# Seam banks, earlier expert weights, experts by pairs, and two transposing transfers per unit in a two-layer transformer kernel

### What is the reference?

```python
h = _layernorm(x) * (1 + ca) + sa
x = x + ga * attn0(h)      # causal; q, k with position table; 16 heads of 128
h = _layernorm(x) * (1 + cb) + sb
x = x + gb * ffn0(h)       # below
# attn0
scores = einsum('bgqtd,bgksd->bgqts', q, k) / sqrt(D)
probs = softmax(where(causal, scores, -inf))
out = einsum('bgqts,bgksd->btgqd', probs, v).reshape(b, t, G*QPG*D) @ wo
# ffn0
probs = softmax(xt @ w_router); topk_p, topk_idx = top_k(probs, 4)
basis = silu(xt @ w_gate) * (xt @ w_up)              # 8 x 128
mix = p / (sum(p) + EPS)                             # p from the amplitudes
out = sum over the top 4 of coeff * (mix[e] @ basis) @ w_down
out += silu(xt @ shared_w_gate) * (xt @ shared_w_up) @ shared_w_down
...
```

### What does the change do?

Four things change together. (a) The group GT-3 = 13 is summed in bank 3 of psS and the group GT-1 = 15 in bank 1 of psT, where both 14 and 15 used psO before; the waits follow. (b) The loads and casts of the expert weights come earlier: steps 98, 102, 115, 118, 122 and 129 instead of 115, 116, 121, 122, 124 and 126, with other places in q_region. (c) The experts run by single pairs, one or two after every step from step 134, instead of five pairs after every third step. (d) p_hl holds the two halves of a unit apart, and each half is turned by a transfer of its own; the high one no longer waits for the low half.

```diff
-        p_hl = slot(1, 3).bitcast(BF16).rearrange("p (s j w n) -> p s j w n", s=NTURN, j=NT, w=2)
-        wgu_f = slot(6, 7).rearrange("p (k n) -> p k n", k=KE)
+        p_hl = slot(1, 3).bitcast(BF16).rearrange("p (s w j n) -> p s w j n", s=NTURN, j=NT, w=2)
+        wgu_f = slot(4, 5).rearrange("p (k n) -> p k n", k=KE)
...
-        wgu = slot(4, 6).bitcast(BF16).rearrange("p (w m k n) -> p w m k n", w=2, m=2, k=KE)
-        wsh = slot(6, 7)[:, 0:1024].bitcast(BF16).rearrange("p (w k n) -> p w k n", w=2, k=KE)
-        wdn = slot(6, 7)[:, 1024:1792].bitcast(BF16).rearrange("p (w k n) -> p w k n", w=2, k=3)
+        wgu = slot(5, 7).bitcast(BF16).rearrange("p (m w k n) -> p w m k n", w=2, m=2, k=KE)
+        wsh = slot(4, 5)[:, 0:1024].bitcast(BF16).rearrange("p (w k n) -> p w k n", w=2, k=KE)
+        wdn = slot(7, 8)[:, 0:768].bitcast(BF16).rearrange("p (w k n) -> p w k n", w=2, k=3)
...
             if G % 2 and G <= GT - 3:
-                return psS[:, 1, :]
-            return psT[:, 1, :] if G > GT and G % 2 else psO[:, :]
+                return psS[:, 3 if G == GT - 3 else 1, :]
+            return psT[:, 1, :] if G % 2 else psO[:, :]
...
         def pv_before(G):
 
-            if G % 2:
-                return G - 2 if G <= GT - 3 or G > GT + 1 else G - 1 if G < GT else -1
-            return G - 1 if G == GT else G - 2
+            return G - 2 if G not in (GT - 3, GT - 1) else -1
...
+        EXPERT_ORDER = [(t, j) for t in range(NT + 3) for j in range(5)]
+
         def expert_steps(st_):
 
-            return [(st_ - NU - 6) // 3] if NU + 6 <= st_ < NU + 20 and (st_ - NU - 6) % 3 == 0 else []
+            k = st_ - NU - 6
+            return EXPERT_ORDER[-(-3 * k // 2):-(-3 * (k + 1) // 2)] if k >= 0 else []
...
-        WSPLIT = [(NT - 1) * HQ + n_ for n_ in (3, 4, 9, 10, 12, 14)]
+        WSPLIT = [(NT - 2) * HQ + n_ for n_ in (2, 6, 19, 22, 26)] + [NU + 1]
...
                 sp.wait_ge(p_hi, u - UT + 1)
-                sp.wait_ge(p_lo, u - UT + 1)
                 sp.wait_ge(pv, G - 1)
-                sp.dma_start_transpose(
-                    pT[:, G % 2, 0:i + 1, :, h % QPG, :].rearrange("p j w n -> p (j w) n"),
-                    p_hl[:, u % NTURN, 0:i + 1, :, :].rearrange("p j w n -> p (j w n)")).then_inc(turned[u % NTURN], 16)
-                if u == 7 * HQ - 2:
-                    sp.wait_ge(scores, 7 * HQ)
+                for w_ in range(2):
+                    if w_:
+                        sp.wait_ge(p_lo, u - UT + 1)
+                    sp.dma_start_transpose(
+                        pT[:, G % 2, 0:i + 1, w_, h % QPG, :],
+                        p_hl[:, u % NTURN, w_, 0:i + 1, :].rearrange("p j n -> p (j n)")).then_inc(turned[u % NTURN], 16)
+                if u == 5 * HQ:
+                    sp.wait_ge(scores, 5 * HQ)
                     sp.dma_start(wgu_f, d["wg"].rearrange("(k p) n -> p k n", p=P)).then_inc(loaded["wgu"], 16)
-                if u == WSPLIT[1] - 1:
+                if u == WSPLIT[1] + 3:
                     sp.wait_ge(w_lo, 2)
                     sp.dma_start(wgu_f, d["wu"].rearrange("(k p) n -> p k n", p=P)).then_inc(loaded["wgu"], 16)
...
+            weights_low(5)
             tree_sum(0)
...
-                        act.wait_ge(turned[u % NTURN], 16 * ((u - UT) // NTURN))
-                    s.activation(p_hl[:, u % NTURN, 0:i + 1, 0, :],
+                        act.wait_ge(turned[u % NTURN], 32 * ((u - UT) // NTURN))
+                    s.activation(p_hl[:, u % NTURN, 0, 0:i + 1, :],
...
-            def experts0(t):
-                for j in range(5):
+            def experts0(t, j):
...
-                if G is not None and lag == (0 if G // NG == TURN - 1 else 1):
+                if G is not None and lag == (0 if G == GT - 3 else 1):
...
                     if u == UT:
+                        pe.wait_ge(oT_lo, GT - 4)
+                    if u == UT + 1:
                         pe.wait_ge(oT_lo, GT - 2)
-                    if u == UT + 1:
-                        pe.wait_ge(var_ready, NSPREAD + 1)
...
                             for turned_ in turned:
-                                pe.wait_ge(turned_, 16 * (G - GT + 1))
-                        if G == GT + 1:
-                            pe.wait_ge(pT_lo, chunk_end[UT - 1])
+                                pe.wait_ge(turned_, 32 * (G - GT + 1))
+                        if G == GT - 3:
+                            pe.wait_ge(var_ready, NSPREAD + 1)
```

More of the change, by code:

```diff
@@ L368, in build_program @@
         proj += [("q", h, n) for n in range(2) for h in range(HQ)]
+        EXPERT_ORDER = [(t, j) for t in range(NT + 3) for j in range(5)]
         def expert_steps(st_):
-            return [(st_ - NU - 6) // 3] if NU + 6 <= st_ < NU + 20 and (st_ - NU - 6) % 3 == 0 else []
+            k = st_ - NU - 6
+            return EXPERT_ORDER[-(-3 * k // 2):-(-3 * (k + 1) // 2)] if k >= 0 else []
         NSTEP = NU + 23
-        EXPERTS_LEFT = range(len([1 for n_ in range(NSTEP) if expert_steps(n_)]), NT + 3)
+        EXPERTS_LEFT = EXPERT_ORDER[sum(len(expert_steps(n_)) for n_ in range(NSTEP)):]
         def at(st_, first):
@@ L740, in weights_high @@
                     act.wait_ge(loaded["wgu"], 16 * (m + 1))
+                    act.wait_ge(scores, (NT - 2 + m) * HQ)
                     s.activation(wgu[:, 0, m, k, :], wgu_f[:, k, :], ACT.Copy).then_inc(w_hi, 1)
@@ L747, in weights_high @@
                     act.wait_ge(loaded["wdn"], 32)
+                    act.wait_ge(scores, NU)
                     s.activation(wdn[:, 0, 0, :], wdn_f[:, 0, :], ACT.Copy).then_inc(w_hi, 1)
@@ L809, in attention @@
                     s.activation(coeffT, norm_bank(i)[:, P:2 * P], ACT.Copy).then_inc(coT_ready, 1)
-            def experts0(t):
-                for j in range(5):
[L813 to L822, removed]
+            def experts0(t, j):
+                if t < NT:
+                    p = 5 * t + j
+                    act.wait_ge(pair_ps, p + 1)
+                    if p >= 4:
+                        act.wait_ge(pair_used, p - 3)
+                    s.activation(act0[:, p % 4, :], psS[:, p % 4, 0:256], ACT.Silu) \
+                        .then_inc(silu_ready, 1)
+                if j == 1 and 1 <= t <= NT:
+                    act.wait_ge(mix_T, t)
+                    s.activation(mcT[:, (t - 1) % 2, 0, :], psT[:, 0, 0:384], ACT.Copy).then_inc(mix_hi, 1)
+                if j < 4:
+                    return
                 if t >= 3:
@@ L860, in _ @@
                 attention(st_)
[L861 to L864, removed]
+                for t, j in expert_steps(st_):
+                    experts0(t, j)
+            for t, j in EXPERTS_LEFT:
+                experts0(t, j)
+                if j < 4:
+                    continue
                 for u in EARLY.get(t, []):
@@ L1126, in attention @@
                     if u >= UT + NTURN:
-                        dve.wait_ge(turned[u % NTURN], 16 * ((u - UT) // NTURN))
-                    v.scalar_tensor_tensor(out=p_hl[:, u % NTURN, 0:i + 1, 1, :],
+                        dve.wait_ge(turned[u % NTURN], 32 * ((u - UT) // NTURN))
+                    v.scalar_tensor_tensor(out=p_hl[:, u % NTURN, 1, 0:i + 1, :],
                                            in0=probs[:, u % 4, 0:(i + 1) * P].rearrange("p (j n) -> p j n", n=P),
-                                           scalar=rinv[:, u % 4:u % 4 + 1], in1=p_hl[:, u % NTURN, 0:i + 1, 0, :],
+                                           scalar=rinv[:, u % 4:u % 4 + 1], in1=p_hl[:, u % NTURN, 0, 0:i + 1, :],
                                            op0=ALU.mult, op1=ALU.subtract).then_inc(p_lo, 1)
@@ new lines, in experts0 @@
+                if t < NT:
+                    p = 5 * t + j
+                    if j == 3 and t in (5, 6, 7):
+                        queries_and_keys(t - 5)
+                    up = psS[:, p % 4, 256:512]
+                    dve.wait_ge(silu_ready, p + 1)
+                    if j == 0:
+                        dve.wait_ge(c_ready, t + 1)
+                        if t >= 2:
+                            dve.wait_ge(basis_sum, t - 1)
+                    if j < 4:
+                        for kk in (2 * j, 2 * j + 1):
+                            k = slice(kk % 2 * P, (kk % 2 + 1) * P)
+                            ins = v.scalar_tensor_tensor(
+                                out=basis[:, b, kk, :], in0=act0[:, p % 4, k], scalar=c_tok[:, t, kk:kk + 1],
+                                in1=up[:, k], op0=ALU.mult, op1=ALU.mult)
+                    else:
+                        if t >= 2:
+                            dve.wait_ge(mix_T, t - 1)
+                        ins = v.tensor_tensor(mcat[:, b, P:3 * P], act0[:, p % 4, :], up, ALU.mult)
+                    ins.then_inc(pair_used, 1)
@@ L1203, in experts0 @@
+                if j == 1 and t >= 3:
+                    xn_later(2 * NT + t - 3)
+                if j < 4:
+                    return
```

(79 more changed lines are left out.)

### What did one profiled run look like?

How to read it: one execution, slowest core, us unless ns; L and a number is a source line. 1 busy time by engine, 2 the same in 40 slices (tenths; PEclk the granted TensorE clock), 3 DMA queues, 4 the chain that set the end, 5 groups by cost and what they waited for, 6 DMA issues and landing times.

```text
span 739.7 us, 12006 instructions
## 1 busy us (share of the span) xinstructions
PE 585.9 (79%) x4251; PEld 374.7 (51%) x4296; DVE 509.7 (69%) x1154; ACT 371.5 (50%) x775; POOL 191.3 (26%) x191
## 2 busy tenths in 40 slices
PE   3866996888897888989989678859763746679997
PEld 1322443656554545545444356647633534557775
DVE  5766776778878699998998723464875525556664
ACT  2443434756767578778887622353333110564342
POOL 3033776434543000000031302242541200430000
PEclk9999997999999899999999999978975655789999
DMA  8400010000001577978999755400177770000000
GB/s 317 188 1 0 29 32 8 1 2 1 2 1 50 108 123 141 172 129 157 178 245 172 128 135 162 204 0 2 48 186 157 99 85 1 1 0 8 15 9 29
DMA packets 173276, 61.53 MB, mean 83 GB/s; under 512 B 161264, under 2 KB 168736, under 8 KB 172448
## 3 DMA queue, kind: packets, MB, share of 16 engines
q1 hardware_dynamic: 164768, 60.22, 36.6%
q10 hardware_dynamic: 8448, 0.53, 0.9%
HBM read 29.27 MB, written 4.19 MB: 45 GB/s over the span
## 4 chain that ended last, share of the span: by engine, by line
PE 44%; DVE 27%; ACT 9%; issue 7%; POOL 4%; DMA 4%; SPq 3%; DVEq 0%; ACTq 0%
PE psS L1453 24%; PE psO L1453 6%; PE psM L1453 5%; PE psT L1453 4%; DVE q_region L1128 2%; POOL q_region L581 2%; PE psT L1569 2%; PE psT L1870 1%; DVE negmax L1111 1%; DMA pt_region<-q_region 1%; DVE wkv_region L1146 1%; ACT wq_region L777 1%; SPq L520 1%; DVE xn L953 1%; DMA packed_heads<-v_region 1%
## 5 line engine op out<-in xcount | busy, mean ns | idle before, releaser
L1453 PE MATMUL psS<-k_region,q_region 128*128 128x512 bf16 (+5 forms) x889 | 170.1, 327 | 17.1 <-POOL q_region L581 5.3
L1453 PEld LDWEIGHTS psS<-k_region,q_region 128*128 128x128 bf16 x896 | 87.5, 102 | 71.3 <-issue 14.5
L777 ACT ACTIVATE wq_region<-psS,negmax 128x128 f32<-128x128 f32 (+7 forms) x128 | 94.9, 741 | 49.6 <-DVE negmax L1111 49.0
L1111 DVE TENSOR_REDUCE negmax<-psS 128x1 f32<-128x128 f32 (+7 forms) x128 | 96.6, 754 | 23.9 <-PE psS L1453 21.7
L1128 DVE SCALAR_TENSOR_TENSOR q_region<-wq_region,rinv,q_region 128x640 bf16<-128x640 f32 (+3 forms) x64 | 70.6, 1105 | 5.4 <-ACT q_region L787 5.2
L1453 PE MATMUL psS<-q_region 128*128 128x256 bf16 (+1 forms) x672 | 65.3, 252 | 2.4 <-issue 2.4
L787 ACT ACTIVATE q_region<-wq_region,rinv 128x640 bf16<-128x640 f32 (+3 forms) x64 | 62.8, 984 | 3.3 <-DMA pt_region<-q_region 3.3
L1453 PE MATMUL psO<-pt_region,v_region 128*128 128x512 bf16 x211 | 57.7, 384 | 5.3 <-DVE wkv_region L1146 4.7
L1453 PEld LDWEIGHTS psS<-q_region 128*128 128x128 bf16 x672 | 54.3, 101 | 10.7 <-issue 2.6
L618 POOL TENSOR_TENSOR wq_region<-wq_region,rinv 128x128 f32<-128x128 f32 (+3 forms) x64 | 46.1, 722 | 49.4 <-DVE rinv L1121 49.4
L588 POOL TENSOR_TENSOR rstd<-ve,mhalf 128x1 f32<-128x1 f32 x16 | 10.6, 666 | 158.3 <-DVE ve L1093 158.3
(11 more groups left out here) (244 smaller groups left out, 1128.7 us busy)
## 6 DMA issues: line engine op xcount, KB each, us to landing
q_region<-in_zeros SPq DMA_DIRECT2D x2, 2048.0 KB, 8.2
pt_region<-in_zeros SPq DMA_DIRECT2D x2, 2048.0 KB, 10.5
q_region<-in_wq SPq DMA_DIRECT2D x1, 2048.0 KB, 12.6
pt_region<-in_wo SPq DMA_DIRECT2D x4, 512.0 KB, 10.4
k_region<-in_w SPq DMA_DIRECT2D x2, 792.0 KB, 5.9
pt_region<-in_wmod SPq DMA_DIRECT2D x1, 1536.0 KB, 15.8
packed_heads<-wq_region SPq DMA_DIRECT2D x2, 768.0 KB, 3.9
q_region<-packed_heads SPq DMA_DIRECT2D x48, 32.0 KB, 2.5
```

Source lines behind the costliest of these rows:

```text
L777: s.activation(probs[:, u % 4, 0:w], psS[:, 2 * (u % 2):2 * (u % 2) + 2, :] .rearrange("p a n -> p (a n)")[:, 0:w], ACT.Exp, bias=negmax[: ...
L1111: v.tensor_reduce(negmax[:, u % 4:u % 4 + 1], psS[:, 2 * (u % 2):2 * (u % 2) + 2, :] .rearrange("p a n -> p (a n)")[:, 0:w], AX.X, ALU.max ...
L1453: return te.matmul(out_, lhsT=lhsT, rhs=rhs, start=start, stop=stop)
```

### How long did it take before?

| | before |
|---|---|
| median of 3 runs | 739.44 us (738.55 to 739.81) |
| profiled execution | 741.46 us, span 739.7 us |
| TensorE matmul busy | 585.9 us (79%) |
| VectorE busy | 509.7 us (69%) |
| ScalarE busy | 371.5 us (50%) |
| GpSimd busy | 191.3 us (26%) |
| bytes moved | 61.53 MB |

### What happened to the run time?

Faster: a run takes 1.5% less time than it did.

| | before | after |
|---|---|---|
| median | 739.0 us (738.39 to 739.81, 4 runs) | 728.29 us (724.67 to 730.64, 4 runs) |
| ratio, 95% interval | | 0.9853 (0.9817 to 0.989) |
| profiled execution, span | 741.46 us, 739.7 us | 730.64 us, 729.0 us |
| TensorE matmul busy | 585.9 us | 579.5 us |
| VectorE busy | 509.7 us | 510.3 us |

What follows compares the result with a forecast made beforehand. TensorE was taken to set the pace, so only its holes could be won: 739.4 - 3 - 2 - 1.5 - 3 + 1.5 = 731.4 us. Expected 731 us, range 721 to 748 us.

Steps and rivals of the forecast that it cites:

- The experts by pairs: TensorE's waits for xn, 3.7 us in one case, get a pair or two in every step; gain about 3 us.
- The seam: Ten microseconds from 234 us: a group's 4.7 us wait for psO goes; about 3 us of 5 won.
- the limit by VectorE: Ten microseconds from 234 us: VectorE is busy 7.84 and its work remains, so only about 3 us are won.
- The second issue: Two issues per unit take about 2.6 us of SyncE, barely fitting the 2.95 us between units; charged 1.5 us.
- The strongest way to the other side: Last tiles: each half costs 1.8 us, 32 units pay 0.65 us each, about 751 us; chance of slower 0.28.
- The last transfer: TensorE's 4.1 us wait for the last turned probabilities: high half starts before low is made; gain about 1.5 us.
- The weights: From 408 to 421 us TensorE idles 3.4 us during expert-weight casts; spreading them from tile six wins about 2 us.

### Why was the prediction right in its sum and wrong in its terms?

The main cause of the gain is the two changes that fill TensorE's holes: the experts by single pairs, worth 9.6 us alone (739.56 to 730.0 us), and the new banks at the seam, worth 5.8 us alone (739.56 to 733.8 us). The two transfers per unit work against them: with them put back to one, and all else as changed, the kernel takes 722.8 instead of 728.3 us. The prediction said 731 us, 8 us below the start, and 728.3 was measured; but the two main gains were forecast too small by a factor of two to three, the cost by a factor of four to six, and that these errors largely cancelled was luck.

**The experts by pairs: forecast 3 us, measured 9.6.** Kind of mechanism right, size wrong, and read from the wrong row. The forecast took as its measure one wait of 3.7 us for xn, the normed tokens; that wait ends some 27 us before the first pair's silu, and with the pairs alone it is still 3.7 us. What the pairs filled are waits further on: 3.5 and 2.0 us for xn and 1.7 us for oT between the first pair and pair 30, 7.2 us in all, are gone. In that stretch TensorE's busy time fell by another 3.4 us for as many matmuls, with the clock granted at 0.95 of full speed instead of 0.89; the forecast had no term for this. In TensorE's program the chain from the projection over residual, norm and transposition has a step for each link, and five pairs after every third step left two steps of three with little to do. Spreading the same pairs over the same steps at the old rate gave 728.7 us, so it is the fineness and not the rate. Which waits are filled depends on the placing: at the old rate the 5.4 us wait for the router's coefficients shrank to 0.2 us, with the pairs at 1.5 per step it stayed. Before, in the ten microseconds from 490 us, over half of which TensorE spent in that wait, the granted clock was 0.50, its level of 1.2 GHz.

**The seam: forecast 3 us, measured 5.8.** A group of weighted values waited 4.7 us for VectorE to empty its bank, and the forecast counted only about 3 us of the hole as won. The step that failed is the limit by VectorE. In the ten microseconds from 234 us, in which TensorE worked only 4.71, VectorE was busy 7.84, so its work was thought to be in the way. With the seam alone changed, VectorE is busy 9.52 of the same ten and TensorE 7.36: VectorE still had idle time to give, mostly a hole that TensorE's own wait had made, and it closed with it. Two more things were left out of the forecast: a second wait there, 2.1 us for the bank of group 13, fell to 0.3 us, and the granted clock of these ten microseconds rose from 0.82 to 1.00. The lead of about 6 us then stayed from tile five to the end of the experts. Which of the new banks, waits and the step of emptying gives how much was not run apart. The Trainium skill, "Perfetto Trace Analysis", section "Matmuls", says that independent matmul groups should rotate through different PSUM banks so that emptying one overlaps the next. The trace agrees: groups 14 and 15 shared a bank, and the 4.7 us wait went when they did not.

**The second issue: forecast 1.5 us, measured 8.9 alone and 5.5 beside the other parts.** The arithmetic of the forecast was nearly right, the reading was not. Two issues take 2.55 us of SyncE (128 issues, median 1.276 us, for half as many blocks as before), and it was said to fit in the 2.95 us between units. But that interval is tile four's, and it holds the hole at the seam that another part of the change closes: with the seam alone the same twelve steps of tile four took 2.51 us each. And when tile five's exponentials ran, sixteen units took 40.9 us before, 2.56 us each. There two issues leave nothing over; two transfers alone made the sixteen units take 45.6 us, 2.85 us each. ScalarE then finds its place in the ring of four not yet turned: its waits for landings went from 3.3 to 16.7 us in the changed kernel (6.4 us with one transfer and all else as changed). With two transfers in tile five alone the time was 743.1 us beside 739.7, and the trace loses 4.1 us there, 0.6 just behind it, and nothing in tile four. This sets the limit of issue time ahead of that of bytes, though the timed interval of 2.1 to 4.8 us would only just leave room for a cost by blocks. Why the cost is 8.9 us alone and 5.5 beside the other parts was not tried. The Trainium skill, "Perfetto Trace Analysis", section "What 'DMA-bound' means", names the issuing engine's sequencer as a resource that can bind by itself; the trace agrees, with 2.55 us of issues in 2.85 us per unit. Its section "DMA Optimizations" says that splitting transfers may let some start sooner, and may end the whole sooner if the transfer engines are generally idle. Here that condition did not hold, with the engines busy 0.79 of the time from 280 to 322 us in the changed kernel, and the split lost.

**The strongest way to the other side** was the same mechanism, put into the wrong place: issues of 1.8 us for each half in the last tiles. Those long issues before (median 2.43 us from 368 us on) did not double: the halves' issues had a median of 1.30 us there in the changed kernel, and the largest loss came in tile five. That the busy transfer engines had made them long, as the forecast had it, no run shows.

**The last transfer: forecast 1.5 us, nothing came.** TensorE waited 4.1 us for the last turned probabilities before, 5.0 us with two transfers, and 3.0 us with one transfer and the rest of the change; in the other kernels with one transfer there it was 3.9 to 5.1 us, so 5.0 says no more than that nothing was gained. The high half did start before the low one, but SyncE had fallen behind: in the chain of waits of the changed kernel six issues stand one behind the other before the last landing,

```profile
420.84 0.79 SPq L471
421.73 1.27 SPq L471
423.05 1.33 SPq L471
424.48 1.28 SPq L471
425.80 1.34 SPq L471
427.24 1.27 SPq L471
428.55 3.27 DMA pt_region<-q_region
```

(start us, us, what). Before, two issues stood there and then a longer landing:

```profile
420.71 2.25 SPq L468
...
423.07 1.35 SPq L468
...
424.52 5.98 DMA pt_region<-q_region
```

What the half saves in landing, SyncE spends in issuing.

**The weights: forecast 2 us, about 1.4 by difference.** Earlier loads and casts were to win back 2 of the 3.4 us that TensorE idled from 408 to 421 us. With one transfer the change is worth 16.8 us; less 9.6 and 5.8 for pairs and seam measured alone, 1.4 us are left for the weights, within the scatter. It is a trade more than a gain. Before, ScalarE stood once for 6.4 us behind GpSimd's subtraction in tile seven, as its waits from 398 to 431 us show:

```profile
ACT q_region L745 <- POOL q_region L596: 6.4, 1, 6.4
```

That wait is gone, and with one transfer the kernel wins 6.7 us between unit 112 and the first experts. But it loses 6.1 us between units 80 and 112, where the loads and casts now stand, 3.7 of them by unit 96, ahead of the first cast. The first explanation after the result, that the second issue made the whole loss of 13 us in these units, was wrong for this half. The load of the gate weights, which goes out behind unit 80, is therefore the likelier cause of these 3.7 us; load and casts were not run apart.

### What carries over to other kernels?

Price a further issue against the shortest interval between units, not an average or the first tile's, and against the interval that the other parts of the change leave: here two issues of 2.55 us cost nothing at 2.95 us and delayed everything behind them at 2.56 us, and the mended seam had brought the 2.95 us down to 2.51. Give every step of a latency chain in an engine's program a small piece of other work rather than a large piece to every third, and size the gain from waits that lie where the pieces go. When a forecast sum comes out right, run its parts alone: here two gains were underestimated by two to three times, and a part that loses 5.5 us was hidden among them.

### What did the hardware show that was not expected?

The least price of an issue of a transposing transfer hardly depended on its size: 1.25 us with 10 to 16 blocks, 1.21 us with 5 to 8. Its landing did: a median of 4.2 us for both halves in one, 3.1 us for one half. The longer issues in the last tiles (median 2.43 us, up to 4.05) did not come again with halves: the longest is 2.5 us in the changed kernel and 3.4 us with two transfers alone, and two medians from 368 us on are 2.6 us, little more than the one long issue before. What made the long ones long stays open.
